# Adjacency products of layers 0 and 3 from f16 halves, two norm shifts moved to GpSimd, and a new order on every engine

**Profiler page.** How to read it: one execution, slowest core, us unless ns; L and a number is a source line. 1 busy time by engine, 2 the same in 40 slices (tenths; PEclk the granted TensorE clock), 3 DMA queues, 4 the chain that set the end, 5 groups by cost and what they waited for, 6 DMA issues and landing times.

```text
span 590.3 us, 14373 instructions
## 1 busy us (share of the span) xinstructions
PE 563.5 (95%) x4163; PEld 412.9 (70%) x4163; DVE 499.7 (85%) x2247; ACT 433.2 (73%) x1163; POOL 289.5 (49%) x412
## 2 busy tenths in 40 slices
PE   6898999999999999999999999999999999999873
PEld 2455677777777777777777777777777777777652
DVE  5867788889888888898989888989888898888774
ACT  4377777777787778777877787778777877777644
POOL 1556554554455445544544454445445544554523
PEclk9699999999999999999999999999999999999997
DMA  8721102020211112121111212121000000000012
GB/s 335 268 85 26 65 8 84 2 90 2 72 56 26 49 54 73 55 72 56 58 37 33 73 55 73 55 73 53 15 7 19 20 19 19 20 19 20 19 37 89
DMA packets 17116, 33.85 MB, mean 57 GB/s; under 512 B 1552, under 2 KB 10000, under 8 KB 16912
## 3 DMA queue, kind: packets, MB, share of 16 engines
q1 hardware_dynamic: 16752, 32.41, 16.7%
q10 hardware_dynamic: 288, 0.52, 0.3%
HBM read 24.54 MB, written 8.39 MB: 56 GB/s over the span
## 4 chain that ended last, share of the span: by engine, by line
PE 90%; DVE 4%; ACT 2%; issue 2%; POOL 1%; POOLq 0%; DVEq 0%; ACTq 0%
PE bank L785 61%; PE bank L871 5%; PE bank L856 4%; PE bank L912 4%; PE bank L845 3%; PE bank L831 3%; PE bank L811 2%; PE bank L822 2%; PE bank L837 2%; PE bank L806 1%; PE bank L779 1%; DVE x L568 1%; POOL x L418 1%; PE bank L909 1%; DVE xt L610 0%
## 5 line engine op out<-in xcount | busy, mean ns | idle before, releaser
L785 PE MATMUL bank<-w_hi,xt 128*128 128x256 f16 (+3 forms) x1792 | 395.9, 296 | 6.8 <-DVE xt L610 4.6
L785 PE MATMUL bank<-w_lo,xt 128*128 128x256 f16 (+3 forms) x896 | 262.1, 296 | 0.0
L785 PEld LDWEIGHTS bank<-w_hi,xt 128*128 128x128 f16 x1792 | 173.6, 100 | 72.4 <-DVE xt L610 6.4
L418 POOL TENSOR_TENSOR x<-x,s 128x256 f32<-128x256 f32 x64 | 46.8, 732 | 189.0 <-ACT s L506 189.0
L785 PEld LDWEIGHTS bank<-w_lo,xt 128*128 128x128 f16 x896 | 87.9, 98 | 41.6 <-issue 0.7
L554 DVE BATCH_NORM_STATS2 bst<-x 128x6 f32<-128x256 f32 x256 | 106.4, 416 | 2.9 <-POOL x L418 2.0
L412 POOL TENSOR_TENSOR rstd<-veps,minus_half 128x4 f32<-128x4 f32 x78 | 80.9, 1038 | 23.6 <-DVE veps L747 16.9
L506 ACT ACTIVATE s<-s 128x256 f32<-128x256 f32 x64 | 26.7, 417 | 70.1 <-DVE s L671 70.1
L568 DVE SCALAR_TENSOR_TENSOR x<-bank,pcol,x 128x256 f32<-128x256 f32 x128 | 60.9, 479 | 6.1 <-PE bank L785 0.3
L421 POOL TENSOR_TENSOR nat<-x,nat 128x256 f16<-128x256 f32 x64 | 43.1, 673 | 37.3 <-ACT nat L528 37.2
L486 ACT ACTIVATE s<-bank 128x512 f32<-128x512 f32 x64 | 38.3, 598 | 29.8 <-PE bank L785 29.7
(11 more groups left out here) (110 smaller groups left out, 1087.2 us busy)
## 6 DMA issues: line engine op xcount, KB each, us to landing
x<-in_x SPq DMA_DIRECT2D x16, 512.0 KB, 4.6
out_x<-x SPq DMA_DIRECT2D x32, 256.0 KB, 2.3
xt_f<-in_x_t SPq DMA_DIRECT2D x15, 512.0 KB, 4.4
adj<-in_adj_t SPq DMA_DIRECT2D x16, 256.0 KB, 4.5
adj<-in_w SPq DMA_DIRECT2D x1, 1024.0 KB, 9.2
x<-in_rows SPq DMA_DIRECT2D x1, 768.5 KB, 7.2
x<-in_w ACTq DMA_DIRECT2D x2, 256.0 KB, 4.5
xt_f<-in_x_t SPq DMA_DIRECT2D x2, 256.0 KB, 4.4
```

What stands on the lines that cost most here:

```text
L418: gp.tensor_tensor(x[:, g, :], x[:, g, :], s0[:, g % 2, 0:D], ALU.add).then_inc(res_done[0], 1)
L785: m = mm(dst, left(a), right(b), start=first and n == 0, stop=last and n == 2, skip_group_check=True)
```

**Timings so far.**

| what | value |
|---|---|
| median time, three runs | 592.95 us |
| the profiled execution: time, span | 592.25 us, 590.3 us |
| busy share: TensorE, VectorE, ScalarE, GpSimd | 95%, 85%, 73%, 49% |
| chain that ended last, share of TensorE | 90% |
| granted TensorE clock, mean | 0.986 |
| fp32 product of layer 0 (L871), records | 128, mean 395 ns |
| VectorE, low half of 128x128 from adj (L682) | 322 ns |
| VectorE, low half of 128x256 from a PSUM bank (L598) | 420 ns |
| VectorE, 128x64 product with keys from PSUM (L575) | 213 ns |
| VectorE, shift `nb`, 128x2 (L688) | 490 ns, 78 times |
| ScalarE, 128x128 high half from adj (L503) | 390 ns |
| ScalarE, copy of a bank, 128x512 (L486); 128x256 (L458) | 598 ns; 382 ns |
| GpSimd, inverse root of 128x4 (L412) | 1038 ns |

**Reference program.**

```python
# x: (64, 128, 256)   adj: (64, 128, 128)   all float32
def layer0(x, adj, W):
    deg = jnp.sum(adj, axis=-1, keepdims=True)
    agg = jnp.einsum('bij,bjf->bif', adj, x) / jnp.maximum(deg, 1e-6)
    return jax.nn.relu(jnp.einsum('bnf,of->bno', jnp.concatenate([x, agg], axis=2), W))

def layer3(x, adj, W_qk, W_v):                 # ATT_DIM = 64
    q, k = jnp.split(jnp.einsum('bnd,ed->bne', x, W_qk), 2, axis=-1)
    v = jnp.einsum('bnd,ed->bne', x, W_v)
    w = jnp.sum(jnp.einsum('bnd,bmd->bnm', q, k) / 8 * adj, axis=-1, keepdims=True)
    return jax.nn.softmax(w, axis=1) * v

x = layernorm(x + layer0(x, adj, W0))          # (x - mean) / sqrt(var + 1e-5)
x = layernorm(x + layer1(x, adj, ...))         # attention-weighted, three hops
x = layernorm(x + layer2(x, adj, mask, ...))
x = layernorm(x + layer3(x, adj, ...))
```

**Change tried.** For each graph ScalarE makes the high f16 half of 16*A and VectorE the low half, into a ring `a16`; they replace the fp32 adjacency in the products of layers 0 and 3. Each of these two products becomes three f16 products; their other operands are split as well (`s0_hi`, `s0_lo` in place of half of `s0`; `k16` beside `qk`). The two shifts `nb` are two GpSimd instructions on 128x1 in place of one VectorE instruction on 128x2. Every engine's loop has its blocks in another order, some of them one step earlier or later (`at(s + 1, ...)`, `at(s - 1, ...)`), the weights' preparation sits in other steps, and the loop has two more steps.

```diff
-FIRST, LAST = HEAD, G + OUT
+FIRST, LAST = HEAD - 1, G + OUT + 1
+A_SCALE = 16.0
+NA = DOT3 - HEAD + 1
+        a16 = sb("a16", [P, NA, 2, P], F16)
...
 # GpSimd
+                    for n in (1, 0):
+                        gp.tensor_scalar(nb[:, n, t:t + 1], mv[:, 3 + n, t, 0:1], rstd[:, 3 + n, t:t + 1], -1.0,
+                                         ALU.mult, ALU.mult).then_inc(nb_done, 1)
...
 # ScalarE
+                    sc.activation(a16[:, g % NA, 0, :], adj[:, g, :], ACT.Copy, scale=A_SCALE).then_inc(a_hi, 1)
+                    sc.activation(s0_hi[:, g % 2, 0:D], b_xw0[:, D:2 * D], ACT.Copy, scale=1.0 / SCALE)\
+                        .then_inc(s0_hi_done, 1)
-                    sc.activation(s0[:, g % 2, 0:2 * D], b_xw0[:], ACT.Copy, scale=1.0 / (X_SCALE * SCALE))\
+                    sc.activation(s0[:, g % 2, :], b_xw0[:, 0:D], ACT.Copy, scale=1.0 / (X_SCALE * SCALE))\
                         .then_inc(s0_done, 1)
...
 # VectorE
-                    v.scalar_tensor_tensor(out=nb[:, :, t], in0=mv[:, 3:5, t, 0], scalar=-1.0, in1=rstd[:, 3:5, t],
-                                           op0=ALU.mult, op1=ALU.mult).then_inc(nb_done, 1)
+                    v.scalar_tensor_tensor(out=a16[:, g % NA, 1, :], in0=adj[:, g, :], scalar=A_SCALE,
+                                           in1=a16[:, g % NA, 0, :], op0=ALU.mult, op1=ALU.subtract).then_inc(a_lo, 1)
+                    v.scalar_tensor_tensor(out=s0_lo[:, g % 2, :], in0=b_xw0[:, D:2 * D], scalar=1.0 / SCALE,
+                                           in1=s0_hi[:, g % 2, 0:D], op0=ALU.mult, op1=ALU.subtract)\
+                        .then_inc(s0_lo_done, 1)
+                    v.tensor_copy(k16[:, g % 2, 0, :], qk[:, g % 2, ATT:2 * ATT]).then_inc(k_hi, 1)
+                    v.tensor_tensor(k16[:, g % 2, 1, :], qk[:, g % 2, ATT:2 * ATT], k16[:, g % 2, 0, :], ALU.subtract)\
+                        .then_inc(k_lo, 1)
...
 # TensorE
-                    mm(b_ay[:, 0:D + 1], adj[:, g, :], s0[:, g % 2, D:2 * D + 1], start=True, stop=True)\
-                        .then_inc(ay_done, 1)
+                    for h in range(2):
+                        mm(b_ay[:, 0:D + 1], a16[:, g % NA, h, :], s0_hi[:, g % 2, :], start=(h == 0), stop=(h == 1),
+                           skip_group_check=True)
+                    mm(b_ay[:, 0:D], a16[:, g % NA, 0, :], s0_lo[:, g % 2, :], start=False, stop=True,
+                       skip_group_check=True).then_inc(ay_done, 1)
-                    mm(b_l3[:, 2 * ATT:3 * ATT], adj[:, g, :], qk[:, g % 2, ATT:2 * ATT], start=True, stop=True)\
-                        .then_inc(ak_done, 1)
+                    split_product(b_l3[:, 2 * ATT:3 * ATT], lambda h: a16[:, g % NA, h, :], lambda h: k16[:, g % 2, h, :],
+                                  True).then_inc(ak_done, 1)
```

More of the change, by code:

```diff
@@ L55 @@
 NSET = (G + DOT3) // 2 + 1
[L58 to L64, removed]
+CENTRE_QK2 = 2
+HI1 = 2
+HI2 = 3
+HI3 = 9
+MEAN_V2 = 1
+M2 = 2
+MEAN3 = 3
 BIAS_SUM = 1
-SCORES = 0
-LO1 = 1
+SCORES = 1
+LO1 = 2
 SCORES_LO = 2
[L69 to L74, removed]
+BIAS = 4
+SUM_QK2 = 1
+CENTRE_V2 = 2
+LO2 = 3
+CENTRE3 = 3
+LO3 = 9
 XTF = 4 * QUAD
@@ L257, in gnn_stack @@
         xw0_done = sem("xw0_done")
+        a_hi = sem("a_hi")
+        a_lo = sem("a_lo")
+        s0_hi_done = sem("s0_hi_done")
+        s0_lo_done = sem("s0_lo_done")
         s0_done = sem("s0_done")
@@ L431, in _ @@
             for s in range(FIRST, LAST):
+                if (g := at(s - 1, L3)) is not None:
+                    t = col(g + STAT[2])
+                    act.wait_ge(qk_done, g + 1)
+                    act.wait_ge(rstd_done, g + STAT[2] + 1)
+                    wait(act, dot_done[3], g - 1)
+                    sc.activation(qk[:, g % 2, :], b_l3[:, 0:2 * ATT], ACT.Copy,
+                                  scale=rstd[:, ROW[2], t:t + 1]).then_inc(qk_saved, 1)
+                if s == HI3:
+                    act.wait_ge(w3_centred, 2)
+                    sc.activation(w3[0][:], w3_f, ACT.Copy, scale=SCALE).then_inc(w3_hi, 1)
                 if (g := at(s, MIX1)) is not None:
@@ L435, in _ @@
                     sc.activation(s1[:, g % 2, :], b_xw1[:], ACT.Copy, scale=1.0 / SCALE).then_inc(s1_done, 1)
[L436 to L440, removed]
+                if s == HEAD:
+                    for c in range(C):
+                        act.wait_ge(w0_loaded[c], 16)
+                        sc.activation(w0[0][:, c, :], w0_f[:, c, :], ACT.Copy, scale=SCALE).then_inc(w0_ready, 1)
+                if (k := set_at(s - 1)) is not None:
+                    act.wait_ge(nmax_done, sets_before(s - 1) + 1)
+                    sc.activation(pexp[:, k % 2, :], b_ay[0:4, SOFT:SOFT + P], ACT.Exp, bias=nmax[:, k, :],
+                                  accum_out=psums[:, k, :]).then_inc(pexp_done, 1)
                 if (g := at(s, MIX1)) is not None:
@@ L469, in _ @@
                         .then_inc(hi3_done, 1)
[L470 to L485, removed]
-                    sc.activation(s0[:, g % 2, 0:2 * D], b_xw0[:], ACT.Copy, scale=1.0 / (X_SCALE * SCALE))\
[L487 to L492, removed]
+                if (g := at(s, RES1)) is not None:
+                    act.wait_ge(h1_done, g + 1)
+                    sc.activation(s1[:, g % 2, 0:D], s1[:, g % 2, 0:D], ACT.Relu).then_inc(relu1_done, 1)
                 if s == HI2:
@@ L519, in _ @@
                     sc.activation(y1[:, g % 2, 0:D], b_y1[:, 0:D], ACT.Copy, scale=1.0 / SCALE).then_inc(y1_done, 1)
+                if (g := at(s, L0)) is not None:
+                    act.wait_ge(s0_lo_done, g + 1)
+                    wait(act, res_done[0], g - 1)
+                    sc.activation(s0[:, g % 2, :], b_xw0[:, 0:D], ACT.Copy, scale=1.0 / (X_SCALE * SCALE))\
+                        .then_inc(s0_done, 1)
+                if (g := at(s, HEAD)) is not None:
+                    if g == 2:
+                        act.wait_ge(xt_half, 16)
+                    if g % QUAD == 0:
+                        act.wait_ge(xt_loaded[g // QUAD % 4], 16 * (g // QUAD // 4 + 1))
+                    wait(act, xw0_done, g - 1)
+                    sc.activation(xt0[:, g % 2, 0, :], xt_f[:, g % XTF, :, :].rearrange("p c n -> p (c n)"), ACT.Copy,
+                                  scale=X_SCALE).then_inc(xt0_hi, 1)
                 if (g := at(s, L2)) is not None:
@@ L628, in _ @@
-                if s == CENTRE_V2:
-                    for c in range(C):
-                        dve.wait_ge(wv2_mean, 1)
-                        v.tensor_tensor(w2_f[:, c, D:2 * D], w2_f[:, c, D:2 * D], b_gate[:, 0:D], ALU.subtract)\
-                            .then_inc(wv2_centred, 1)
+                aggregate(1, at(s - 1, RES1))
+                stats(0, at(s - 1, L0))
+                if (k := set_at(s - 1)) is not None:
+                    dve.wait_ge(pexp_done, sets_before(s))
+                    v.reciprocal(pinv[:, k, :], psums[:, k, :]).then_inc(pinv_done, 1)
@@ L690, in _ @@
-                aggregate(1, at(s, RES1))
-                if s == LO2:
-                    dve.wait_ge(w2_hi, 2)
-                    v.scalar_tensor_tensor(out=w2[1][:], in0=w2_f, scalar=SCALE, in1=w2[0][:],
-                                           op0=ALU.mult, op1=ALU.subtract).then_inc(w2_lo, 1)
-                if s == SUM_QK2:
-                    dve.wait_ge(w2_loaded, 32)
-                    v.tensor_reduce(sum2[:], wqk2_t, AX_X, ALU.add).then_inc(wqk2_summed, 1)
-                    dve.wait_ge(wqk2_summed, 1)
-                    v.tensor_scalar(mean2[:], sum2[:], -1.0 / D, None, ALU.mult).then_inc(mean2_done, 1)
+                if RES1 <= s - 1 < G + STAT3:
+                    flat = veps[:].rearrange("p r t -> p (r t)")
+                    one = col(s - 1) - 2 * D12 + D23
+                    step = NT - D23 + D12
+                    for n in (1, 2, 3):
+                        wait(dve, aggr_done[n], s - 1 - STAT[n] + 1)
+                    v.scalar_tensor_tensor(out=veps[:, 1:4, col(s - 1)], in0=flat[:, one:one + 2 * step + 1:step], scalar=LN_EPS,
+                                           in1=mv[:, 1:4, col(s - 1), 1], op0=ALU.mult, op1=ALU.add).then_inc(veps_done, 1)
@@ new lines, in _ @@
+                if (g := at(s, MIX1)) is not None:
+                    r = g % 2
+                    dve.wait_ge(ty_done, g + 1)
+                    v.tensor_scalar(rsum[:, r, :], b_mix[:, D:D + 1], ROW_EPS, None, ALU.add).then_inc(rsum_done, 1)
+                if s == CENTRE3:
+                    for c in range(C):
+                        dve.wait_ge(w3_mean, 1)
+                        v.tensor_tensor(w3_f[:, c, :], w3_f[:, c, :], b_l3[:, 0:3 * P], ALU.subtract)\
+                            .then_inc(w3_centred, 1)
@@ new lines, in _ @@
+                gate(2, at(s, GATE2))
+                if (g := at(s, MIX1)) is not None:
+                    r = g % 2
+                    dve.wait_ge(rsum_done, g + 1)
```

(184 more changed lines are left out.)

333 lines of the change are left out of this document (129 added, 204 removed).

**Forecast.** TensorE was taken as the bound, busy all 100 us; savings of 0.11 and 0.055 us for each of 64 graphs make 10.6 us, less about 1 us lost at the start, giving 584 us, range 576 to 598.

**Effect.** Slower: a run takes 3.5% more time than it did.

The changed kernel takes 613.66 us (median of four runs, 612.55 to 614.78) against 592.85 us for the kernel before: a ratio of 1.035, 95% interval 1.0329 to 1.0372. It is 3.5% slower, outside the range of 576 to 598 us.

The account below looks back on a forecast made before the run.

Parts of the forecast that it names:

- TensorE's side: Products of layers 0 and 3 on TensorE: f16 saves 0.11 and about 0.055 us a graph, 10.6 us over 64 graphs.
- The loss at the start: Start of the kernel: about 1 us lost, as high and low halves stand between layer 0's two products.
- It fits, with little room: VectorE in the steady part: about 0.55 us more a step, about 8.05 us in a step of about 8.35.
- forecast 96%: VectorE's share of a step after the change: about 8.05 us of about 8.35, against 88% before.
- The waits that the prediction did warn of: VectorE in the steady part: with little room, its every wait for a bank now threatens TensorE; no size given.
- The rival: Shift's 0.49 us is a stall another small VectorE instruction inherits; VectorE needs 8.55 us or more, near 600 us; slower 0.25.

**Why the prediction was wrong.**

**The main cause.** The change made the kernel 3.5% slower (613.66 against 592.85 us) because VectorE stands still behind GpSimd at up to three instructions of a step, in a loop through TensorE that the f16 halves had filled up. Those that wait have two SBUF operands (the low halves of `xt`, which is x transposed, 709 ns in the mean and 406 at best, and of `ams`, the adjacency times layer 2's mask, 548 and 332) or are the fp32-to-f16 cast of the keys from SBUF (511 and 170). With two GpSimd instructions cut from 256 columns to 4 and VectorE untouched, `xt` took 408 and `ams` 342 ns and the kernel 580.2 us: 33 us less, where 64 graphs times 507 ns make 32.4. With the key halves taken from the PSUM bank instead, the cast's place took 268 ns, the low half behind it 5 ns more, and the kernel 598.9 us: 15 us less, 64 times 238 ns.

**TensorE's side held, and more.** It was forecast that three f16 products in place of an fp32 one save TensorE 0.11 us a graph in layer 0 and about 0.055 in layer 3. Layer 0's product went from 0.44 to 0.33 us as forecast. Layer 3's went from 0.22 to 0.11, but half of that came with the order: in the new order with the fp32 products kept it took 0.16 to 0.17 us, so the f16 form alone saves the 0.055 forecast. The saving is real, but it was worth nothing while TensorE waited about 0.5 us a step for the low key half (26.7 us in 53 waits). Where GpSimd's two instructions were cut to 4 columns, the kernel came to 580.2 us, 12.4 us below the kernel before; that kernel leaves work out, so this is what the waits hid and not a time to be had as it stands. The loss at the start, put at about 1 us, was 0.7: layer 0's first residual sum began at 11.9 us in place of 11.2.

**The step that failed: "It fits, with little room".** VectorE was put at about 8.05 us in a step of 8.35. The new work was priced at its unblocked or assumed cost: 0.42 us for the half of layer 0's product (measured 0.424), 0.32 for A's (0.267), 0.3 for both key halves, which took 0.511 and 0.267 us. And instructions that the change only moved were taken at their old price, while `xt` and `ams` grew by 0.29 and 0.23 us a step (from 420 and 322 ns). VectorE's busy time came to 94.46 us of 100 in steps of 8.94 us in the mean, so 8.44 us a step; a part of that is standing still, which the records count as busy. A busy share near the forecast 96% was thus no sign of room. With the two GpSimd instructions cut short, it was 93.94 us of 100 in steps of 8.32, so 7.82 us: without most of the waits the new work would have fitted, below the 8.05 forecast. The waits that the prediction did warn of, VectorE's for a bank, were not the cause: the longest of them, for layer 0's product, fell from 21.2 to 12.1 us in all.

**Busy time was not enough to go by.** Even at 94% VectorE could not keep up, since one path has to pass in each step: TensorE from layer 3's product to layer 0's, then VectorE from there through `ams`, the sums of layers 0 and 1, `xt` and the keys to layer 3's next product. In a step of 8.73 us these took 4.2 us of TensorE and 4.3 us of VectorE, waits and all. Adding up an engine's work leaves out where in the step a wait falls. With the new order but the old fp32 products the same two waits are there (708 and 513 ns), yet the kernel took 585.8 us, faster than before: then VectorE was busy 86 us of 100 and TensorE all of them.

**The rival was the near one, half right and undersized.** The prediction named as its other side that the 0.49 us of the shift was a wait that another small instruction of VectorE would inherit, ending near 600 us; it gave slower a chance of 0.25. The shift was indeed mostly a wait: put back on VectorE in a place where GpSimd has just finished, it took 0.168 us. But not one instruction waits in its stead, and no small one; three do, with about 0.3 us (`xt`), 0.2 us (`ams`) and 0.25 to 0.35 us (the cast) against the 0.32 us that the shift had lost. Nor did they inherit it because the shift went: with the shift back on VectorE they took 713, 544 and 509 ns all the same. What put `xt` and `ams` beside GpSimd is the new order; the cast is itself new. The diff showed which of the instructions moved or added have two SBUF operands, and that GpSimd's loop was reordered too; which of them would meet a GpSimd instruction it could not show to a tenth of a microsecond.

**The same wait in the Trainium skill.** The Trainium skill, page "SBUF — State Buffer", section "Who interferes with whom", states that VectorE and GpSimd share a pair of SBUF ports as an exclusive lock, that VectorE instructions with two SBUF inputs contend with a GpSimd instruction that reads SBUF, and that copies and casts can do so as well, in the modes that take both ports. The trace agrees: `xt` with two SBUF inputs took 898 ns in the median beside GpSimd and 407 when the GpSimd instruction was short, and in the cast's place 511 ns became 268 when the operand came from PSUM. That the cast ran in such a mode no run here shows.

**What is left open.** The new order with fp32 products is 6.8 us faster than the kernel before; how much of that is the order and how much the shifts' move was not separated (the shift back on VectorE costs 4.3 us in the changed kernel, where VectorE is short of time). Nor was it tried whether another order of GpSimd's loop alone keeps the whole of GpSimd's work and the gain of the halves.

**What to carry to other kernels.**

Before moving work to VectorE or reordering it, list which of its instructions read two operands from SBUF or cast within it, and which GpSimd instruction will run at that moment; price each at its shortest time plus what is left of that GpSimd instruction, here up to half a microsecond. Where one operand can come from PSUM, take it from there: for the keys that alone brought back 15 of the 21 us lost. A record far over the shortest of its own kind can hold a wait that the profile counts as busy time, and a small instruction with a long mean (0.49 us for 128x2, 0.128 at best) is the trace's hint that others put beside GpSimd may wait too.

**What the runs showed of the hardware that was not expected.**

- A small instruction of VectorE waited as long as a large one: two elements a partition took 599 ns in the median and 128 at best (the shift, before), 128x256 took 898 and 406 (`xt`, after), so about 0.47 and 0.49 us.
- GpSimd waits for VectorE as well: its residual sum of layer 0, 727 ns in the median, has a mean of 823 ns in the changed kernel, and 732 before. Where it took 1.03 us, `xt` beside it took 0.41; where `xt` took 0.90, it took 0.72. Its longest, 1518 ns, is no sign of the change: before, it was 1395.
- A three-part f16 product of 64 columns costs TensorE 0.11 us, half of the 0.22 us of the fp32 product it replaces, although it is three matmuls against two records; of 256 columns 0.33 against 0.44 us. The fp32 product of 64 columns took 0.16 to 0.17 us where another fp32 matmul stood ahead of it; why, was not tried.
